# Attention with top-k masking: the loop over the batches written out on four engines

**Profiler page.** One profiled execution on the slowest core, in us unless ns is written; L12 is line 12 of the kernel. 1 busy time (PEld: TensorE's weight loads), 2 busy tenths in 40 slices (PEclk: granted clock), 3 DMA queues, 4 the chain that ended last, 5 costly groups with the idle time before them and its releaser, 6 DMA issues. The chain is left out here.

```text
span 794.5 us, 19683 instructions
## 1 busy us (share of the span) xinstructions
PE 588.1 (74%) x5479; PEld 458.2 (58%) x5480; DVE 494.4 (62%) x2593; ACT 322.5 (41%) x1236; POOL 199.0 (25%) x344
## 2 busy tenths in 40 slices
PE   4547777777777777777269798898989898870597
PEld 1236666666666666665155566666666666560496
DVE  3685555555555555554508687979797979953242
ACT  4212222222222222223434555746656555450263
POOL 2290000000000000000010635434553636344243
PEclk9555555555555555555765788868877788595699
DMA  4280000000000000000030101101010100001231
GB/s 140 77 289 0 0 0 0 0 0 0 0 0 0 0 0 0 0 0 1 6 101 1 54 15 42 54 2 54 1 54 1 54 2 0 1 1 59 76 88 50
DMA packets 13360, 24.29 MB, mean 31 GB/s; under 512 B 2118, under 2 KB 7366, under 8 KB 13180
## 3 DMA queue, kind: packets, MB, share of 16 engines
q1 hardware_dynamic: 11980, 20.96, 8.2%
q0 software_dynamic: 1184, 2.83, 1.0%
q10 hardware_dynamic: 144, 0.00, 0.0%
HBM read 18.46 MB, written 5.32 MB: 30 GB/s over the span
## 5 line engine op out<-in xcount | busy, mean ns | idle before, releaser
L467 PE MATMUL bank<-h_hi,wh 128*128 128x8 f16 x2304 | 115.4, 169 | 90.9 <-DVE h_hi L424 90.9
L467 PEld LDWEIGHTS bank<-h_hi,wh 128*128 128x128 bf16 x2304 | 91.3, 105 | 110.9 <-DVE h_hi L424 110.9
L455 PE MATMUL bank<-xn_in,wi 128*128 (+1 forms) x392 | 120.5, 401 | 3.5 <-PEq L147 3.5
L438 ACT ACTIVATE sig<-bank 128x24 f32<-128x24 f32 x192 | 36.9, 192 | 166.8 <-PE bank L467 166.8
L455 PEld LDWEIGHTS bank<-xn_in,wi 128*128 128x128 f32 x392 | 98.6, 311 | 5.1 <-issue 5.0
L1138 DVE MATCH_REPLACE8 rest<-m,rest 128x192 f32<-128x192 f32 x288 | 95.6, 341 | 0.0
L416 DVE SCALAR_TENSOR_TENSOR cell<-sig 128x8 f32<-128x8 f32 x192 | 34.7, 181 | 85.9 <-ACT sig L438 85.9
L1133 DVE MAX8 m<-rest 128x8 f32<-128x192 f32 x288 | 83.5, 344 | 0.0
L540 POOL MEMSET ones<- 8x128 f32 x1 | 0.2, 194 | 308.6 <-POOLq L362 308.6
L444 ACT ACTIVATE tanh_c<-cell 128x8 f32<-128x8 f32 x192 | 40.2, 209 | 73.3 <-DVE cell L420 73.3
L424 DVE TENSOR_TENSOR h_hi<-sig_o,tanh_c 128x8 f16<-128x8 f32 x192 | 36.3, 189 | 52.9 <-ACT tanh_c L444 52.9
(11 more groups left out here) (231 smaller groups left out, 1126.4 us busy)
## 6 DMA issues: line engine op xcount, KB each, us to landing
ew<-expert SPq DMA_DIRECT2D x16, 258.0 KB, 2.7
xw<-expert SPq DMA_DIRECT2D x1, 4112.0 KB, 14.9
ew<-expert SPq DMA_DIRECT2D x16, 256.5 KB, 3.3
scr_x<-blank SPq DMA_DIRECT2D x1, 2441.5 KB, 20.4
xs<-scr_x SPq DMA_DIRECT2D x19, 128.5 KB, 2.1
tw<-tokw SPq DMA_DIRECT2D x1, 512.0 KB, 3.4
x_sb<-xT SPq DMA_DIRECT2D x1, 512.0 KB, 4.5
h_in<-txtT SPq DMA_DIRECT2D x1, 512.0 KB, 6.8
```

Of the source, the lines that this page charges most:

```text
L438: act.activation(sig[:, :, :, 1], ifg_ps[k][:, 0:3 * GB].rearrange("p (g s b) -> p g s b", g=3, s=G)[:, :, q, :], ACT.Sigmoid).then_inc(s_ ...
L455: pe.matmul(o, wi[:, j * P:(j + 1) * P], xn_in[:, cols], start=(j in (0, 3)), stop=False, skip_group_check=True)
L467: return pe.matmul(gate_out(j, k, q * B, (q + 1) * B), wh[w][:, j * P:(j + 1) * P], h[:, :], start=False, stop=False, skip_group_check=True)
```

**Timings so far.**

| what | before |
| --- | --- |
| device time, median of 3 runs | 797.23 us (795.71 to 798.06) |
| span of the profiled execution (its own time is not given apart from it) | 794.5 us |
| PE busy over the span | 588.1 us (74%) |
| DVE busy | 494.4 us (62%) |
| ACT busy | 322.5 us (41%) |
| POOL busy | 199.0 us (25%) |
| PE busy from 495 to 670 us | 31.1 to 31.3 us in each 35 us |
| DVE busy from 495 to 670 us | 29.2 to 31.9 us in each 35 us |

**Task.**

```python
def _L0_ffn_ref(x, ...):          # per batch: 2 of 8 experts, two GELU layers each
    ...
    h = jax.nn.gelu(jnp.einsum('bsd,edh->ebsh', x, w1) + b1[:, None, None, :], approximate=False)
    eo = jax.nn.gelu(jnp.einsum('ebsh,eho->ebso', h, w2) + b2[:, None, None, :], approximate=False)
    return jnp.einsum('ebso,be->bso', eo, g)

def _L1_attn_ref(x, W_qkv, W_o):  # x after a layernorm; 8 heads of 16, TOP_K = 32
    qkv = x @ W_qkv.T
    ...
    S = jnp.einsum('bhqd,bhkd->bhqk', Q, K) / jnp.sqrt(jnp.float32(hd))
    A = jax.nn.softmax(S, axis=-1)
    vals, idx = jax.lax.top_k(A, TOP_K)
    ...
    tkA = jnp.zeros_like(A).at[bi, hi, qi, idx].set(vals)
    Hd = jnp.einsum('bhqk,bhkd->bhqd', tkA, V)
    values = Hd.transpose(0, 2, 1, 3).reshape(B, N, E)
    return values @ W_o.T
```

**Modification.** The loop over the batches is replaced by Python's own loop on the four engines: the bodies of batches 1 to 6 stand six times in the instruction streams of PE, ACT, DVE and POOL. Order, tiles and arithmetic of the bodies are the same; semaphore targets and offsets become constants, and the branch at the end of each pass is gone. The loop on SyncE stays.

```diff
-            def iterations(eng, body):
-
-                body(0, False, True)
-                with eng.Fori(1, B - 1) as b:
-                    body(b, True, True)
-                body(B - 1, True, False)
+            def iterations(body):
+
+                for b in range(B):
+                    body(b, b > 0, b < B - 1)
...
-                    iterations(pe, body)
+                    iterations(body)
...
-                    iterations(act, body)
+                    iterations(body)
...
-                    iterations(dve, body)
+                    iterations(body)
...
-                    iterations(pool, body)
+                    iterations(body)
```

**Outcome.** The kernel now needs 1.1% more time.

With the loop written out the kernel takes 806.15 us (804.66 to 808.63) beside 797.64 us before (795.71 to 800.11): a ratio of 1.0112, interval 1.0079 to 1.0145. It became slower by about 1.1%, outside the predicted range.

What follows compares the result with a forecast made beforehand. PE was taken to set the pace, so nearly all of DVE's 19.7 us would become waits. PE's idle time would fall 0.4 us in each of six bodies, about 2.5 us: 797.2 - 2.5 = 794.7 us, range 784 to 799.

Steps and rivals of the forecast that it cites:

- DVE's idle time at the jumps: At five loop jumps: DVE's 3.94 us each, about 19.7 us, nearly all turns into waits for ACT's exponentials.
- The register arithmetic that goes: Before waits and offsets on PE: its removal saves a tenth of 3.87 us idle, 0.4 us a body, about 2.5 us.
- PE's busy time is a given: In the loop bodies: PE is busy 31.13 of 35 us; unsaid, the sum cut only idle time.
- The strongest way to a slower end: PE stalls on longer code, 2.40 us in each of six bodies: 14.4 us more, 811.6 us; slower had chance 0.13.

**Why the prediction was wrong.**

The prediction was 794.7 us, range 784 to 799, with a chance of 0.13 for a slower kernel; the measured time is 806.15 us. Three steps carried its sum, and a fourth its way to a slower end.

*DVE's idle time at the jumps, 3.94 us a jump and about 19.7 us in all, turns into waits for ACT's exponentials, because PE sets the pace.* Right. DVE's waits for the exponentials rose from 6.0 to 35.8 us over the six bodies. With only DVE and POOL written out, which takes away the gaps at the jumps, the kernel took 795.27 us beside 795.88 (ratio 0.9990, 0.9962 to 1.0018).

*The register arithmetic that goes shortens PE's own path, by a tenth of its 3.87 us of idle time, 0.4 us a body.* This step failed, in its sign. (Its 0.4 us in six bodies are 2.4 us; the sum took 2.5.) Ahead of the second expert's output, most of the arithmetic stood in front of the wait that ends last, ACT's copy, so that its going shortened nothing. And with constants the waits were regrouped, so that two instructions instead of one stand behind that wait. PE's wait ahead of the second expert's output rose from 0.81 to 1.00 us, and a body with the same granted clock (0.77) from 37.37 to 37.66 us. Over the six bodies PE's idle time grew by 3.0 us, where 2.5 us were to go.

*PE's busy time is a given.* This was not said, but the sum took it so, and here lies the size of the loss. The same 1032 matmuls of the six bodies took 203.20 us of PE's time instead of 194.04, at a granted clock of 0.77 instead of 0.80. That is 9.2 of the 12.1 us by which the six bodies grew; idle time is the other 3.0 us. 4.7 us of this were hidden in the profiled execution by an earlier start of the first body.

The main cause, outright: writing out PE and ACT changed where their waits stand, the hand-overs between the two became longer by some tenths of a microsecond a body, and TensorE spends more time at half clock (105.9 us instead of 85.3 in the six bodies). That the loss lies in these two engines, and that the place of the waits decides, is shown by runs. With only PE and ACT written out the kernel took 808.92 us, the whole loss. With everything written out, but the long-fulfilled waits of PE and ACT put on instructions ahead, so that the last wait stands on the matmul or the activation itself, PE's wait was 0.73 us, the clock 0.85, and the kernel took 783.16 us (ratio 0.9856, 0.9787 to 0.9925). With the loops left in place and only PE's hand-over lengthened, to about 1.25 us, it took 817.23 us at a clock of 0.76. So more waiting instructions behind the last wait cost time with the loop in place, and fewer win it with the loop gone. That it is the length of the hand-overs that tips the clock is argued, not shown.

*The strongest way to a slower end: PE waits for its longer code, 2.40 us in each of six bodies, 811.6 us.* The end was slower, but not in this way: no wait of PE's matmuls after is put down to code: each ends with ACT or POOL, and the longest in the six bodies is 1.1 us.

What stays open: why a few tenths of a microsecond tip the clock. With PE's half of the repaired waits alone, PE's idle time was that of the loops (22.8 against 22.7 us in six bodies) and the clock still 0.77 and the time 802.95 us; with ACT's half alone it was 802.71 us. Both together won 23 us. So the clock does not hang on the sum of the pauses alone; it may hang on where they lie in the body, or on what precedes them. Each trace is one execution, too, and the runs of one program can lie 8 us apart (with both halves repaired, three at 782.75 to 783.44 us and one at 791.27). No run held the clock fixed, so the clock's share is read from granted clock and busy time, not from a run without it. Nor is it shown why body 1 began 4.7 us earlier. Body 0, which is written out before and after, had a clock of 0.75 there instead of 0.69, and in the other traces it took 32.1 to 36.6 us whether PE kept its loop or not; so the earlier start need not come from the change.

**What to carry to other kernels.**

Where one engine paces a stage, look at what stands between the wait that ends last and the instruction it releases: writing out a loop turns register waits into constants, the waits are regrouped, and the one that matters may end up in front of others that have long come. Put the long-fulfilled waits on instructions ahead, and the last one on the working instruction itself; here that made the difference between 806 and 783 us. And PE's busy time is no constant: compare the granted clock before summing its matmuls. A pause of PE can cost several times its length: with the loops in place, 2.6 us of added waits in six bodies made them 18.5 us longer (235.22 us instead of 216.75).

**What the runs showed of the hardware.**

- At each of the five jumps of the hardware loop DVE stood idle for 2.31 to 2.55 us, and for 1.42 to 1.56 us more two instructions later, though PE showed no such gap: its longest wait at the first jump was 0.51 us, for ACT. The Trainium skill, "Runtime: NRT & Kernel Launch", section "Instruction fetch mechanics", has a taken branch force a fetch of its target's code where that is not in the window at hand, and names this as one reason why kernels prefer full unrolling. DVE's gaps agree: the trace moves three instruction packets of 8 KB about each jump (at 493.4, 495.8 and 498.3 us about the first), and the gaps went when the code was written out. That each gap is such a fetch is not shown. The advice did not hold for the time, which rose by 1.1%.
- In this stage TensorE's granted clock falls to half several times, though PE is busy nearly 90% of the time and its pauses are 0.5 to 1.1 us each. The Trainium skill, "TensorE: Matmul & The Clock Gate", section "A second HAM failure mode: psum-queue depth-cycling", tells of a bf16 matmul kernel whose short pauses between groups make the clock swing between its two levels. The traces here, of a stage in fp32, agree: one fall in a body comes right behind pauses of 1.00, 1.11 and 0.78 us.
- Most bodies have one of three lengths: 34.13 to 34.15 us (clock 0.85, all six with the repaired waits), 35.8 to 35.9 us (0.81, five of six with the loops) and 37.4 to 37.7 us (0.77, the others and three of six after the change), although the hand-overs between them differ by some tenths only.
